# Attention scores two groups ahead, four probability buffers, and the second attention's key projection moved to the head of its group

**Profile.** How to read it: one execution, slowest core, us unless ns; L and a number is a source line. 1 busy time by engine, 2 the same in 40 slices (tenths; PEclk the granted TensorE clock), 3 DMA queues, 4 the chain that set the end, 5 groups by cost and what they waited for, 6 DMA issues and landing times. The chain is left out here.

```text
span 830.4 us, 15792 instructions
## 1 busy us (share of the span) xinstructions
PE 664.6 (80%) x5534; PEld 552.3 (67%) x5534; DVE 509.2 (61%) x1341; ACT 348.9 (42%) x975; POOL 235.2 (28%) x202
## 2 busy tenths in 40 slices
PE   5696999999998989885448378798867693899985
PEld 5585877777787868774338345565646683788875
DVE  5577666666666666668597648677666631344343
ACT  2454465555656555643023135464432221444320
POOL 3064233333333333332560400000000274000472
PEclk8989999999999999997659769999985897699998
DMA  9000000000000000000510033333301002042144
GB/s 298 26 2 1 8 1 7 0 6 0 6 0 6 0 0 0 0 1 1 160 56 1 25 79 79 77 83 87 78 22 36 17 27 73 1 142 83 43 76 52
DMA packets 47164, 34.47 MB, mean 42 GB/s; under 512 B 4149, under 2 KB 42043, under 8 KB 47118
## 3 DMA queue, kind: packets, MB, share of 16 engines
q1 hardware_dynamic: 43902, 27.55, 12.2%
q0 software_dynamic: 2640, 5.08, 3.3%
q10 hardware_dynamic: 576, 1.25, 0.4%
HBM read 18.63 MB, written 5.77 MB: 29 GB/s over the span
## 5 line engine op out<-in xcount | busy, mean ns | idle before, releaser
L375 POOL TENSOR_TENSOR probs<-probs,rec 128x1024 f32<-128x1024 f32 x64 | 121.2, 1894 | 251.7 <-DVE rec L806 251.7
L454 ACT ACTIVATE probs<-psS,nmx 128x256 f32<-128x256 f32 x256 | 118.0, 473 | 117.1 <-DVE nmx L797 117.1
L797 DVE TENSOR_REDUCE nmx<-psS 128x4 f32<-128x1024 f32 x64 | 78.1, 1222 | 23.8 <-PE psS L589 23.4
L2108 DVE TENSOR_TENSOR m_a<-m_s,m_psU 128x256 f32<-128x256 f32 (+1 forms) x96 | 42.2, 443 | 66.9 <-ACT m_s L1921 66.8
L1921 ACT ACTIVATE m_s<-m_psG 128x256 f32<-128x256 f32 (+1 forms) x96 | 38.6, 402 | 94.7 <-PE m_psU L1835 94.7
L600 PE MATMUL psT<-ident,probs 128*128 128x128 f32 x512 | 70.6, 283 | 6.5 <-POOL probs L375 6.5
L589 PE MATMUL psS<-k,q 64*128 64x256 f32 x512 | 74.4, 411 | 0.0
L600 PEld LDWEIGHTS psT<-ident,probs 128*128 128x128 f32 x512 | 60.2, 146 | 8.5 <-POOL probs L375 8.3
L616 PE MATMUL psM<-probs,v 128*64 128x128 f32 x512 | 54.9, 293 | 9.5 <-ACT probs L464 9.5
L802 DVE COPY probs<-psT 128x512 f32<-128x512 f32 x64 | 44.1, 690 | 27.4 <-PE psT L600 27.2
L464 ACT COPY probs<-psT 128x512 f32<-128x512 f32 x64 | 37.6, 587 | 45.8 <-PE psT L600 45.5
(11 more groups left out here) (273 smaller groups left out, 1700.2 us busy)
## 6 DMA issues: line engine op xcount, KB each, us to landing
s_kc<-k1T SPq DMA_DIRECT2D x16, 256.0 KB
s_k_blocks<-k1T SPq DMA_DIRECT2D x64, 48.0 KB
s_q_blocks<-s_q1T SPq DMA_DIRECT2D x64, 48.0 KB
rgu_raw<-in_L_ffn_rg SPq DMA_DIRECT2D x8, 256.0 KB, 3.5
rgu_raw<-in_L_ffn_ru SPq DMA_DIRECT2D x8, 256.0 KB, 4.3
rd<-in_L_ffn_rd SPq DMA_DIRECT2D x8, 256.0 KB, 4.9
gathered<-zeros SPq DMA_DIRECT2D x1, 1280.0 KB
x<-in_x SPq DMA_DIRECT2D x4, 256.0 KB, 12.2
```

Of the source, the lines that this page charges most:

```text
L375: pool.tensor_tensor(part, part, rec[:, unit, :].rearrange("p (h k) -> p h k", k=1).to_broadcast([P, 4, 256]), ALU.mult).then_inc(probs_sc ...
L454: last = act.activation(pr[:, unit, r, i, :], psS[:, unit, r, 256 * i:256 * i + 256], ACT.Exp, bias=nmx[:, unit, h:h + 1], accum_out=total ...
L797: dve.tensor_reduce(nmx[:, unit, :], psS[:, unit, :, :].rearrange("p r (i k) -> p (r i) k", i=2), AX_X, ALU.max, negate=True).then_inc(max ...
L2108: dve.tensor_tensor(dst, s[:, k % 2, 0:n], psU[:, k % 2, 0:n], ALU.mult).then_inc(a_ready, 1)
```

**Starting point.**

| What | Value |
|---|---|
| Time, median of 3 (lowest, highest) | 824.68 us (823.59, 828.37) |
| Profiled execution: its time, its span | 832.13 us, 830.4 us |
| Busy share of the span: PE, weight loads, DVE, ACT, POOL | 80%, 67%, 61%, 42%, 28% |
| Window 86 to 338 us: PE busy in each 36 us | 33.0 to 34.7 us |
| Exponentials, L454: 128x256, x256, mean | 473 ns |
| Row maxima, L797: 128x1024, x64, mean | 1222 ns |
| Scaling, L375 on POOL: 128x1024, x64, mean | 1894 ns |

**Task.**

```python
def _L0_xattn_ref(queries, keys, values, ...):
    q = (queries @ wq_w + wq_b).reshape(B, S, H, DK).transpose(0, 2, 1, 3)
    k_proj = keys @ wk_w + wk_b
    v_proj = values @ wv_w + wv_b
    k_ext = concatenate([k_proj, broadcast(mk)], axis=1)     # 128 + 128 memory keys
    v_ext = concatenate([v_proj, broadcast(mv)], axis=1)
    ...
    scores = einsum('bhsd,bhtd->bhst', q, k) / sqrt(DK)
    attn = softmax(scores, axis=-1)
    out = einsum('bhst,bhtd->bhsd', attn, v)
    return out.transpose(0, 2, 1, 3).reshape(B, S, H * DV) @ wo_w + wo_b

x = x + _L0_xattn_ref(_layernorm(x), ctx_1024, ctx_1024, ...)
x = x + _L0_ffn_ref(_layernorm(x), ...)
x = x + _L1_xattn_ref(_layernorm(x), ctx_1024, ...)   # its keys are ctx_1024 @ Wkv[:, :128] + bkv
x = x + _L1_ffn_ref(_layernorm(x), ...)
```

**Patch.** Scores, maxima and exponentials run two groups ahead instead of one. The scaled probabilities get four buffers instead of two; scores keep their two. ScalarE copies the transposes of a group before it does the exponentials of the group two on, and reads q out after both. VectorE reads the attended values out before the maximum. In groups 4 and 6 the key projection of the second attention, with both halves of its reading out, goes from the end of the group to its start, and from behind the value projection to ahead of "pv4" and "pv6" in the order of the fills.

```diff
--- before.py
+++ after.py
@@ -142,7 +142,7 @@
 
 FILLS_BEFORE = ["xt", "q0", "k0", "v0", "q1", "k1", "v1", "wo", "q2", "k2", "v2", "ka", "q3", "k3", "kb"]
 FILLS_ROUND = ["pv0", "v3", "xt", "wo", "pv1", "k0", "q0", "pv2", "v0", "pv3", "k1", "q1",
-               "pv4", "v1", "ka", "pv5", "k2", "q2", "pv6", "v2", "kb", "pv7", "k3", "q3"]
+               "ka", "pv4", "v1", "pv5", "k2", "q2", "kb", "pv6", "v2", "pv7", "k3", "q3"]
 FILLS_LAST = ["pv0", "v3", "wo", "pv1", "pv2", "pv3", "pv4", "pv5", "pv6", "pv7", "pv8", "wo'"]
 HALVED = ["xt", "ka", "kb"]
 FILLS_ABSENT_FIRST = 2
@@ -261,10 +261,10 @@
         nmx = sb("nmx", [P, 2, 4])
         total = sb("total", [P, 2, 4])
 
-        probs = sb("probs", [P, 4096])
-        w_raw = probs[:, 4096 - 3 * HD:4096].rearrange("p (w n) -> p w n", w=3)
-        pr = probs[:, 0:2048].rearrange("p (u r i k) -> p u r i k", u=2, r=2, i=2)
-        pT = probs[:, 2048:4096].rearrange("p (u r t s) -> p u r t s", u=2, r=2, t=4)
+        probs = sb("probs", [P, 6144])
+        w_raw = probs[:, 6144 - 3 * HD:6144].rearrange("p (w n) -> p w n", w=3)
+        pr = probs[:, 0:4096].rearrange("p (u r i k) -> p u r i k", u=4, r=2, i=2)
+        pT = probs[:, 4096:6144].rearrange("p (u r t s) -> p u r t s", u=2, r=2, t=4)
         rows = probs[:, 0:P]
         rec = sb("rec", [P, 2, 4])
 
@@ -372,7 +372,7 @@
             def scale_probs(quad, unit):
                 pool.wait_ge(rec_ready, quad + 1)
                 part = pr[:, unit].rearrange("p r i k -> p (r i) k")
-                pool.tensor_tensor(part, part, rec[:, unit, :].rearrange("p (h k) -> p h k", k=1).to_broadcast([P, 4, 256]),
+                pool.tensor_tensor(part, part, rec[:, unit % 2, :].rearrange("p (h k) -> p h k", k=1).to_broadcast([P, 4, 256]),
                                    ALU.mult).then_inc(probs_scaled, 1)
 
             def weights_of_ffn(step):
@@ -394,12 +394,12 @@
                     pool.tensor_tensor(w1f[:, 1, :], w_ffn[:, 0, :], w1f[:, 0, :].bitcast(F32), ALU.subtract).then_inc(ffn_set, 1)
 
             for quad in range(8):
-                scale_probs(quad, quad % 2)
+                scale_probs(quad, quad % 4)
                 if quad:
                     weights_of_ffn(quad - 1)
-            with pool.Fori(4, 4 * PAIRS) as two:
-                for unit in range(2):
-                    scale_probs(two * 2 + unit, unit)
+            with pool.Fori(2, 2 * PAIRS) as four:
+                for unit in range(4):
+                    scale_probs(four * 4 + unit, unit)
 
         N_CONSTS = 4
 
@@ -444,14 +444,15 @@
                                           bias=cols[:, R_BQ + m:R_BQ + m + 1])
                 last.then_inc(misc_done[bank], 1)
 
-            def exps(quad, unit):
+            def exps(quad, slot):
+                unit = slot % 2
                 act.wait_ge(max_ready, quad + 1)
 
-                at_least(act, pT_full, quad * 2 - 2)
+                at_least(act, pT_full, quad * 2 - 6)
                 for r in range(2):
                     for i in range(2):
                         h = 2 * r + i
-                        last = act.activation(pr[:, unit, r, i, :], psS[:, unit, r, 256 * i:256 * i + 256], ACT.Exp,
+                        last = act.activation(pr[:, slot, r, i, :], psS[:, unit, r, 256 * i:256 * i + 256], ACT.Exp,
                                               bias=nmx[:, unit, h:h + 1], accum_out=total[:, unit, h:h + 1])
                 last.then_inc(probs_ready, 1)
 
@@ -478,18 +479,19 @@
             keep_q(before, 3)
             hi_of_fill(before, "kb")
             exps(0, 0)
+            exps(1, 1)
 
             def attention_round(r):
                 for g in range(8):
                     quad = r.pair * 8 + g
-                    if not (r.last and g == 7):
-                        exps(quad + 1, (g + 1) % 2)
+                    if g in (4, 6) and not r.last:
+                        hi_of_fill(r, "ka" if g == 4 else "kb")
                     copy_pT(r, g, quad)
+                    if not (r.last and g >= 6):
+                        exps(quad + 2, (g + 2) % 4)
                     if not r.last:
                         if g == 0:
                             hi_of_fill(r, "xt")
-                        if g in (4, 6):
-                            hi_of_fill(r, "ka" if g == 4 else "kb")
                         if g % 2:
                             keep_q(r, g // 2)
 
@@ -590,14 +592,14 @@
                                          start=i == 0, stop=True, skip_group_check=True)
                 last.then_inc(scores_full, 1)
 
-            def transpose_probs(unit, quad):
+            def transpose_probs(slot, quad):
                 pe.wait_ge(probs_scaled, quad + 1)
                 for r in range(2):
                     at_least(pe, pT_ready[r], quad)
                     for i in range(2):
                         for kt in range(2):
                             c = 2 * i + kt
-                            last = pe.transpose(psT[:, r, c * P:(c + 1) * P], pr[:, unit, r, i, kt * P:(kt + 1) * P], ident[:])
+                            last = pe.transpose(psT[:, r, c * P:(c + 1) * P], pr[:, slot, r, i, kt * P:(kt + 1) * P], ident[:])
                     last.then_inc(pT_full, 1)
 
             def attend(r, g, quad, with_v1=False):
@@ -644,6 +646,7 @@
             evacuated(before, "q0")
             evacuated(before, "k0")
             scores(0, 0, 0, 0)
+            scores(1, 0, 1, 1)
             pe.wait_ge(consts_loaded, 16 * N_CONST_DMA)
 
             def attention_round(r):
@@ -651,13 +654,16 @@
                 for g in range(8):
                     quad = r.pair * 8 + g
                     mm = g // 2
-                    if not (r.last and g == 7):
-                        nxt = (g + 1) % 8
+                    if g in (4, 6) and not r.last:
+                        project_k1(r, "ka" if g == 4 else "kb")
+
+                    if not (r.last and g >= 6):
+                        nxt = (g + 2) % 8
                         if nxt % 2 == 0:
 
                             for name in "qk":
-                                evacuated(r if g == 7 else prior, f"{name}{nxt // 2}")
-                        scores(nxt % 2, nxt // 2, nxt % 2, quad + 1)
+                                evacuated(r if g == 6 else prior, f"{name}{nxt // 2}")
+                        scores(nxt % 2, nxt // 2, nxt % 2, quad + 2)
                     if g == 1 and not r.first:
                         evacuated(r, "pv0")
                         project_out_and_v1(r, "wo", True, False)
@@ -680,9 +686,7 @@
                             project_q_or_k(r, f"q{mm}")
                         if g in (2, 4, 6):
                             project_v(r, mm - 1)
-                        if g in (4, 6):
-                            project_k1(r, "ka" if g == 4 else "kb")
-                    transpose_probs(g % 2, quad)
+                    transpose_probs(g % 4, quad)
 
             attention_round(rounds[0])
             with pe.Fori(1, PAIRS - 1) as pair:
@@ -841,18 +845,20 @@
                 else:
                     lo_of_fill(before, "ka" if mm == 2 else "kb", -1)
             row_max(0, 0)
+            row_max(1, 1)
+            invert_total(0, 0)
 
             def attention_round(r):
                 for g in range(8):
                     quad = r.pair * 8 + g
-                    if not (r.last and g == 7):
-                        row_max(quad + 1, (g + 1) % 2)
-                    if r.first and g == 0:
-                        invert_total(0, 0)
+                    if g in (4, 6) and not r.last:
+                        lo_of_fill(r, "ka" if g == 4 else "kb", r.pair)
                     if g == 1 and not r.first:
                         residual_and_v1(r, "wo", True, False, r.pair)
                     if not (r.first and g == 0):
                         keep_attended(r, g)
+                    if not (r.last and g >= 6):
+                        row_max(quad + 2, g % 2)
                     if g == 0:
                         keep_v(r, 3)
                     if not r.last:
@@ -866,8 +872,6 @@
                     if not r.last:
                         if g == 0:
                             lo_of_fill(r, "xt")
-                        if g in (4, 6):
-                            lo_of_fill(r, "ka" if g == 4 else "kb", r.pair)
                         if g == 4 and not r.first and r is not LAST_BUT_ONE:
                             normalise(r.pair + 2)
                     if r.first:
```

**After the run.** Run time went up by 2.9%.

The changed kernel takes 850.27 us (median of 4 runs, 847.22 to 853.01) against 824.13 us (median of 4, 822.93 to 828.37): ratio 1.0291, 95% interval 1.0251 to 1.033, or +26.1 us.

The account below looks back on a forecast made before the run. TensorE was taken to set the pace, its gaps being unemptied psM banks. Per round 1.4 + 2 x 2.7 - 3.6 = +3.2 us, +22 us over seven; some 5 us back in the last: net +17, 841 us, range 822 to 857.

Parts of the forecast that it names:

- Running scores two groups ahead buys little in rounds 0 to 6.: First attention, rounds 0 to 6: VectorE's and ScalarE's waits are slack and no transposes wait for probabilities, so little gain.
- The waits of groups 5 and 7 for k1T (the second attention's keys) and for the attended values go: 3.6 us a round.: Groups 5 and 7: bank waits of 0.86 us (k1T) and 0.95 us (attended) go, 25 us over seven rounds.
- The value projection of group 0 waits for q: +1.4 us.: Group 0: the value projection reusing q's bank began at 1.91 us and must wait until 3.4, an estimated +1.4 us.
- Groups 4 and 6 lose 2.7 us each: the attended product held to 3.4 us after the copy, the value projection to 5.3.: Groups 4 and 6: attention product held from 1.6 to 3.4 us, value projection from 2.6 to 5.3: +2.7 us each.
- The last round, with no projections, gives some 5 us back.: Last round, no fills: the chain scores, maximum, exponentials, scaling is exposed; a second group ahead may return some 5 us.
- The strongest way to the other side: q's copy-out and k1T's halves find TensorE late; new waits near 1 us a round, about 805 us; faster given 0.17.

**Why the prediction was right.**

The prediction said 841 us, slower, within 822 to 857; the changed kernel took 850.3 us against 824.1 before.

**The main cause is ScalarE's order.** The change put the four exponentials of the group two on ahead of the two reads that empty the banks of psM, q's and the high half of the second attention's keys (ScalarE's rounded part of them; VectorE makes the rest, the low half). TensorE, which sets the pace, then stands before a full bank. Written out in a row, ScalarE's copies and exponentials stand in the same order in both kernels: behind the copy of a group's transposes come the exponentials of the group two on, which in the kernel before open the next group. What moved in that row are the reads. With both reads put ahead of the exponentials, and everything else of the change kept, the kernel took 813.9 us instead of 850.3: 36 us, more than the 26 us that were lost. With q's read alone put ahead it took 846.2 us, because the high half still stood behind the exponentials and groups 4 and 6 still took 7.1 us (4.6 before the change).

ScalarE shows no reordering: q's read began at 260.24, behind an exponential that ran from 259.79 for 0.49 us, though the last matmul of q had ended at 256.97. The Trainium skill (PSUM — Partial Sum Buffer, "Engine vs sequencer instructions") says that ScalarE, VectorE and GpSimd work off strict queues; the trace agrees with those two rows.

The prediction's steps, each against what was measured:

- *"Running scores two groups ahead buys little in rounds 0 to 6."* The trace of the kernel before bears it out (from 86 to 338 us the transposes are not among its waits), but no run shows it by itself: the second group ahead alone, with the key projection left where it was, took 869.2 us, and there q is read out behind the exponentials too. And it is too narrow as a general statement. With the same order on ScalarE (transposes' copy, q, high half, exponentials) and the key projection first, one group ahead took 835.7 us and two took 813.9. With one group ahead and VectorE's low half ahead of the row maximum, the transposes were copied late and TensorE's loads stood still 1.19 us before the attended product, with two groups ahead 0.33. But these two kernels differ also in whether VectorE takes the maximum before or after the attended copy, and the wait for the attended values in group 5 was 1.62 us in the one and 0.5 in the other, so the 22 us are not shown to be the second group's alone.
- *The waits of groups 5 and 7 for k1T (the second attention's keys) and for the attended values go: 3.6 us a round.* Mis-sized a little: the two groups together fell by 2.8 us. Group 5 kept a wait of 0.5 us for the attended values, which VectorE reads out behind a normalisation of which one instruction took 1.92 us beside GpSimd's scaling; in round 6, which has no normalisation, group 5 takes 4.59 us.
- *The value projection of group 0 waits for q: +1.4 us.* It waited 1.46 us; the group grew by 1.13. (The start it is counted from, 1.91 us after the copy, was read in group 4; in group 0 of the kernel before it was 1.98.)
- *Groups 4 and 6 lose 2.7 us each: the attended product held to 3.4 us after the copy, the value projection to 5.3.* Measured 3.20, 5.16, and 2.53 and 2.51 us of group length. Two slips offset each other here: VectorE's low half ended 1.05 us behind the high half in the rows before the change, where the sum took 0.8, but the high half itself ended 4.06 us after the copy, where the sum had 4.4.
- *Left out of the sum:* group 2, whose value projection waits 0.55 us for q and which grew by 0.63 us; and the first group of all, 1.3 us later.
- *The last round, with no projections, gives some 5 us back.* It gave 4.6 (42.62 to 38.02 us), as TensorE's waits for the copies of the transposes fell from 8.7 to 3.3 us. The 5 us had been an estimate without a sum, and a part of the 4.6 goes with a higher granted clock (0.96 against 0.89), so the agreement in size is partly luck.

So the mechanism and the direction held; the net was 20.8 us in the first attention of the profiled executions, and 26.1 us between the medians, where 17 had been summed. A steady round lost 3.87 us where 3.2 were counted, mostly by the smaller gain in groups 5 and 7 and the term of group 2. Where the other 5 us of the 26.1 went is open.

The strongest way to the other side, that q's reading out and the key halves find TensorE late anyway, did not happen: TensorE was early by 1.73 us for q and by 1.11 us for the key halves in group 4.

**What to carry to other kernels.**

When work is moved earlier on an in-order engine to build slack, list what now stands behind it: a read that frees a shared PSUM bank is urgent, work needed only two groups later is not. The Trainium skill (Perfetto Trace Analysis, "Matmuls") advises rotating matmul groups through banks so that reading out overlaps the next matmuls; this kernel rotates through two, and the trace shows that the rotation hides the reading only where the reading engine comes to it in time (0.33 us before the attended product in one order, 1.73 in the other). Removing one of two waits in a row may gain nothing: with q alone read out ahead of the exponentials its wait was gone, but the wait for k1T in group 4 grew from 1.11 to 2.51 us and the group stayed at 7.1.

**What was not expected of the hardware.**

Equal waits of TensorE did not cost the same. In the kernel with q's read alone put first, TensorE's weight loads stood still twelve times in rounds 1 to 6 for 2.36 to 2.52 us before the value projection of groups 4 and 6 (the matmuls, whose ends are modelled, for 2.12 to 2.28); in the stretch after it the granted clock was below 1.00 in seven cases (0.50 in two of them, over the first 1.7 us) and stayed at 1.00 in five. Four rounds with such a fall took 9.7 us more than four like the round without, of which some 8 us go with the falls and 1.5 us with a slower first group that other kernels have too. In that kernel the granted clock from 84 to 400 us was 0.96 on average; in the changed kernel, where the same standing still is split by the attended product into 1.73 and 1.11 us, it was 0.99. These are one trace each; what decides whether such a wait costs the clock is not shown. The Trainium skill (TensorE: Matmul & The Clock Gate, "What's actually happening") knows two states, 1.2 and 2.4 GHz; the stretches at 0.50 and 1.00 agree.

One VectorE instruction stood still beside GpSimd. Each instruction of the normalisation (128x128, L707 or L711) took 0.31 to 0.35 us, but 1.91 to 1.95 us where it started just after GpSimd's scaling of the probabilities (1.9 us) had begun, and it then ended with the scaling. That happened once in each of five rounds of the changed kernel and of three of the four kernels tried; in the kernel before, and with the second group ahead alone, the two did not overlap and it did not happen.
